# Graph network kernel: the order and the queues of the preparation's loads and clears

## The chip, the cores and the metric

The kernel runs on one core of one Trainium2 chip. The metric is the device time of one execution in microseconds (us), taken as the median of several runs. The engines are TensorE (PE), VectorE (DVE), ScalarE (ACT), GpSimd (POOL) and SyncE (SP). SP computes nothing; its program is a list of DMA issues and waits.

## The reference

Two graph layers stand one after the other on 100,000 nodes with 64 values each. A table `x` goes through a normalisation and ReLU, then through an Exphormer block (two layers of edge attention, output matrix, layer norm, feed-forward net, layer norm), is added to `x`, and goes once more through normalisation, ReLU and a third edge attention layer. Everything is float32. There are 25,000 directed edges, sorted by `dst`; the first layer pair uses them with edge attributes. Cut to what matters:

```python
h = relu(layernorm(x))
for l in range(2):                           # block 0, D = 64, 4 heads
    s = sum(K[src] * Q[dst] * E) / sqrt(16)  # per edge and head
    score = exp(clip(s, -5, 5))
    attn = segment_sum(V[src] * score, dst) / (segment_sum(score, dst) + 1e-6)
    h1 = layer_norm(h + attn @ wo + bo, g1, b1)
    h = layer_norm(h1 + relu(h1 @ w1 + b1) @ w2 + b2, g2, b2)
x = x + h
h = relu(layernorm(x))                       # block 1, one head, softmax by dst
x = x + layer_norm(h + segment_sum(attn * v[src], dst) @ o_w.T + o_b) * ln_g + ln_b
```

## The kernel before, in words

**Phases.** A node that is no edge's target needs only the node part. So the kernel has six phases: `("dense", l)` and `("edge", l)` for l = 0, 1, 2. A dense phase runs over all nodes as if they had no edges; the edge phase after it recomputes the rows that are edge targets and scatters them over the dense result. All five engines meet in a barrier after each phase. In `("dense", 0)` and `("dense", 1)` a step is a pair of units, 2048 nodes: 49 steps, each of a load of 512 KB (`X`), normalisation on DVE and ACT, matmuls on PE, and a store of 512 KB (`normed` from `N`). DVE sums and centres pair m (lines 1028 and 1038) four steps before PE finishes it. `X` has two slots, so the load of a pair waits until the pair two before it is centred (`x_centred`). Within a step SP issues the load (line 463), the store (506) and then whatever `puts(step)` gives.

**Gather.** During a dense phase POOL gathers the rows of both ends of all edges of the next edge phase: 25 units of 16 indirect DMAs (line 651) into the four slots of `GB`. SP writes a full slot to memory (`ends`, `put`, line 511) at steps 2, 3, 5, 7, 9, 11, 13, ... , 47 of the phase. POOL waits for that before it fills the slot again.

**Preparation.** Ahead of the first phase the following is made.

- DVE clears tiles (lines 912 to 926). After each group it adds 1 to `ones_set`, so SP and POOL know when the tiles they load into are clear: 1 after the index tiles, 2 after the weight tiles and `vec`, 3 after `X`.
- SP loads the edge indices (semaphore `e_loaded`, six DMAs). `src_i` and `dst_i` are 125 rows of 25 runs of 8 numbers, 3125 runs each. `prev_i` and `next_i` hold the neighbouring `dst` at each run's ends: 124 rows of 25 single numbers, 3100 runs each, and one row of 24 single numbers each.
- SP then issues 31 small loads (`w_loaded`, line 413): 23 of columns into `vec`, six of 64x64 matrices into `wtmp`, and `gain_row` and `shift_row`. POOL issues the 13 loads of the other matrices (`m_loaded`).
- DVE waits for the indices, makes `through` (`runs_ready`), and then the gather and scatter indices (`idx_ready`), on which POOL's gather waits.
- PE waits for `w_loaded`, `m_loaded` and `idx_ready`. Then PE and DVE fold the weights together (lines 1305 to 1021). At its end DVE gives the last of four counts of `prep`; ACT, DVE, SP wait for all four before the first phase.
- SP loads `X` for pairs 0 and 1 (`start_early`) after its small loads. It then writes `through` to memory as `runs` (line 612, 3200 single numbers), waits for `prep` and for the landing of `runs` (`runs_stored`), and reads `runs` back to all 68 rows of `throughT` (line 615, 850 KB). Only after that does it enter the first phase. `throughT` is read in the edge phases alone; DVE waits for `runs_loaded` ahead of `("edge", 0)`.

Of the kernel before, what the change touches and what calls it, by code (L numbers as in the profile page):

```python
# [24 lines left out]
GP = 8  # L25
# [8 lines left out]
PW = D + 4  # L34
# [76 lines left out]
def build(nc, x, src, dst, edge_attr, WQ, WK, WE, WV, WO, bO, ln1_g, ln1_b, W1, b1, W2, b2, ln2_g, ln2_b,  # L111
# [4 lines left out]
    with ctx:  # L116
# [279 lines left out]
        @block.sync  # L396
        def _(sp):

            sp.wait_ge(ones_set, 1)
            def by_unit(t):  # L400
                return t.rearrange("(u p g) -> p u g", p=EP, g=GP)

            def columns(t):
                return t.rearrange("p (u g) -> p u g", g=GP)

            sp.dma_start(columns(src_i[0:EP, :]), by_unit(src)).then_inc(e_loaded, 16)
            sp.dma_start(columns(dst_i[0:EP, :]), by_unit(dst)).then_inc(e_loaded, 16)
            sp.dma_start(prev_i[1:EP, :], by_unit(dst)[0:EP - 1, :, GP - 1]).then_inc(e_loaded, 16)
            sp.dma_start(prev_i[0:1, 1:EUNITS], by_unit(dst)[EP - 1:EP, 0:EUNITS - 1, GP - 1]).then_inc(e_loaded, 16)
            sp.dma_start(next_i[0:EP - 1, :], by_unit(dst)[1:EP, :, 0]).then_inc(e_loaded, 16)  # L410
            sp.dma_start(next_i[EP - 1:EP, 0:EUNITS - 1], by_unit(dst)[0:1, 1:EUNITS, 0]).then_inc(e_loaded, 16)
            def load(to, what):
                sp.dma_start(to, what).then_inc(w_loaded, 16)


            sp.wait_ge(ones_set, 2)
            for q in range(2):
                p = slice(64 * q, 64 * q + 64)
                for name, v in pairs:
                    k = names[f"{name}0"]  # L420
                    load(vec[p, k:k + 2], v.rearrange("l p -> p l"))
                for name, v in vectors:
                    load(col(name)[p, :], v.rearrange("(p a) -> p a", a=1))
            load(vec[:, names["fb0"]:names["fb0"] + 2], b1.rearrange("l p -> p l"))
            for k, m in enumerate((qk_w, v_w, o_w)):
                for q in range(2):
                    load(wtmp[:, k, 64 * q:64 * q + 64], m)
            load(gain_row[:, :], ln2_g[1:2, :].to_broadcast([128, D]))
            load(shift_row[:, :], ln2_b[1:2, :].to_broadcast([128, D]))

            def node_rows(t, n, parts=slice(0, 128)):
                m = parts.stop - parts.start
# [151 lines left out]
            def run(ph):  # L584
                k = PHASES.index(ph)
                if ph[0] == "edge":
                    periods(units(ph), -1, 5, edges(ph))
                else:

                    def puts(step):  # L590
                        if ph in DENSE:
                            for u, at in enumerate(put_steps(ph[1])):
                                if at == step:
                                    put(ph[1], u)

                    if ph in PAIRED:
                        periods(PAIRS, 0, 5, update(ph), puts)
                    else:
                        periods(units(ph), -1, 7, update(ph), puts)
                    if ph in DENSE:  # L600
                        for u, at in enumerate(put_steps(ph[1])):
                            if at > (PAIRS - 1 if ph in PAIRED else UNITS):
                                put(ph[1], u)
                if k + 1 < len(PHASES):
                    ahead(PHASES[k + 1])
                barrier(sp, ph)


            sp.wait_ge(ones_set, 3)
            start_early(PHASES[0], load_x)  # L610
            sp.wait_ge(runs_ready, 1)
            sp.dma_start(runs[0, :].rearrange("(u p) -> p u", p=128), through[:, :]).then_inc(runs_stored, 16)
            sp.wait_ge(prep, 4)
            sp.wait_ge(runs_stored, 16)
            sp.dma_start(throughT[:, :], runs[0:1, :].to_broadcast([PW, EUNITS * 128])).then_inc(runs_loaded, 16)
            for ph in PHASES:
                run(ph)

# [1 line left out]
        @block.gpsimd  # L620
        def _(pool):
            for c in owner["pool"]:
                pool.sem_inc(c.sem, AHEAD)
            pool.memset(ident[:, :], 0.0).then_inc(pool_set, 1)
            pool.wait_ge(pool_set, 1)
            pool.affine_select(out=ident[:, :], in_=ident[:, :], compare_op=ALU.not_equal, fill=1.0,
                               base=0, pattern=[[-1, 128]], channel_multiplier=1).then_inc(pool_set, 1)

            pool.wait_ge(ones_set, 2)
            for q in range(2):  # L630
                p = slice(64 * q, 64 * q + 64)
                for to, m in ((WKS, WK), (WVS, WV), (WQS, WQ), (WES, WE), (WOS, WO)):
                    pool.dma_start(to[p, 0:2, p], m.rearrange("l a b -> a l b")).then_inc(m_loaded, 16)
                pool.dma_start(W1S[p, :, :], W1.rearrange("l a b -> a l b")).then_inc(m_loaded, 16)
            pool.dma_start(W2S[:, :, :], W2.rearrange("l a b -> a l b")).then_inc(m_loaded, 16)
            pool.wait_ge(idx_ready, 1)
            pool.drain().then_inc(prep, 1)

            def hold(sem_, value):

                pool.wait_ge(sem_, value)
                pool.sem_inc(passed, 1)

            def gather(l):

                for u in range(EUNITS):
                    slot, turns = gather_slot(l, u)
                    if turns:
                        pool.wait_ge(ends_out[slot], 16 * turns)
                    for g in range(2 * GP):  # L650
                        pool.indirect_dma_start(out=GB[:, slot, g, :], out_offset=None, in_=table[l][:, :],  # L651
                                                in_offset=bass.IndirectOffsetOnAxis(ap=gidx[:, u, g:g + 1], axis=0)
                                                ).then_inc(gathered[slot], 16)

            def scatter(ph, u):

                w(pool, last(ph).done(ph, u))
                for g in range(GP):
                    k = u.n * GP + g
                    pool.indirect_dma_start(out=result[ph[1]][:, :],  # L660
                                            out_offset=bass.IndirectOffsetOnAxis(ap=sidx[:, k:k + 1], axis=0),
                                            in_=leaving(ph)[:, u.slot, g, :], in_offset=None,
                                            bounds_check=N - 1, oob_is_err=False).then_inc(scattered.sems[u.slot], 16)

            def stored(ph):
                for h in range(2):
                    w(pool, rows_stored.done(ph, Unit(2 * ((groups(ph) + 1 - h) // 2 - 1) + h)))

            def scattered_all(ph):
                for h in range(2):  # L670
                    pool.wait_ge(scattered.sems[h], GP * (scattered.base[ph][h] + 16 * ((EUNITS + 1 - h) // 2)))

            def norm_x(ph, u):
                g, h = 2 * GP, u.slot
                hold(*x_rstd_ready.done(ph, u))

                hold(*ends_in_psum.before(ph, u))
                pool.tensor_tensor(out=N0[:, h, :, :], in0=XM[:, h, :, :],  # L678
                                   in1=st0[:, h, 3, :].unsqueeze(2).to_broadcast([128, g, D]), op=ALU.mult
                                   ).then_inc(x_normed.sem, 1)  # L680

            def edges(ph):
                def body(at):
                    if ph in RAW:
                        for u in at(2):
                            norm_x(ph, u)
                    for u in at(-3):
                        scatter(ph, u)
                return body

            for ph in PHASES:
                if ph[0] == "dense":
                    gather(ph[1])
                if ph[0] == "edge":
                    stored(("dense", ph[1]))
                    periods(EUNITS, -3, 2, edges(ph))
                    scattered_all(ph)
                barrier(pool, ph)
# [3 lines left out]
        def _(act):  # L702
            act.add_instruction(mybir.InstLoadActFuncSet(name=nc.get_next_instruction_name(), act_func_set_id=LN_EXP_SET,
                                                         engine=mybir.EngineType.Activation))
            for c in owner["act"]:
                act.sem_inc(c.sem, AHEAD)
            act.drain().then_inc(prep, 1)
            act.wait_ge(prep, 4)

# [185 lines left out]
        def _(dve):  # L895
# [21 lines left out]
                dve.memset(t[:, :, :], 0.0)  # L917
            dve.memset(vec[:, :], 0.0)
            chain(dve.drain())
            dve.memset(X[:, :, :, :], 0.0)  # L920
            chain(dve.drain())
            for t in (EA, S, N0, X2, PAY):
                dve.memset(t[:, :, :, :], 0.0)
            for t in (first, carryT, *heads):
                dve.memset(t[:, :], 0.0)
            chain(dve.drain())
            dve.memset(eps_col, EPS)
# [640 lines left out]
```

## Time and profile before

| | us |
|---|---|
| median of 3 runs | 3003.6 (3002.55 to 3004.01) |
| the profiled execution: its own time | 3007.01 |
| the profiled execution: span | 3005.2 |
| PE busy in the span | 2378.5 (79%) |
| DVE busy | 2328.9 (77%) |
| ACT busy | 1966.2 (65%) |
| POOL busy | 1962.5 (65%) |

Times of the trace count from the span's start. A row of the timeline begins with its start and its length. "SPq" is the time that an issue takes on SP, not the transfer; the landing shows in who waits for it. The views read are the chain that ended last (shares and pieces in order of time), the timelines of SP, DVE and POOL in the first 130 us and at the end of the first phase, the list of waits, and the table of stretches with DMA share and GB/s.

### The profile page before, as it was taken

How to read it: one execution, taken by the hardware profiler on the slowest of the kernel's cores; microseconds unless marked ns; L12 is line 12 of the kernel's file. 1: busy time of each engine (PE TensorE's matmuls, PEld its weight loads, DVE VectorE, ACT ScalarE, POOL GpSimd, SP SyncE). 2: the span in 40 equal slices, each digit the busy share in tenths (PEclk: the TensorE clock that was granted, in tenths of full speed). 3: DMA queues.
4: the chain of work that ended last, by engine and by line, in shares of the span. 5: the costliest groups of instructions: out<-in, count | busy, mean ns of one | idle time of the engine just before them, and what ended most of it. 6: DMA issues, size and time to landing. Idle time of an engine off the chain costs nothing.

```text
span 3005.2 us, 33079 instructions
## 1 busy us (share of the span) xinstructions
PE 2378.5 (79%) x10005; PEld 1088.2 (36%) x10005; DVE 2328.9 (77%) x3281; ACT 1966.2 (65%) x3798; POOL 1962.5 (65%) x1869
## 2 busy tenths in 40 slices
PE   0899999958888859999997788884777775177773
PEld 0333333324444423333332444441333332044442
DVE  4888888858999638888886576773999997289993
ACT  0899999945666548888886455552788886145552
POOL 5677777604777767777772155555777777547776
PEclk9999999979999979999998899997999999588887
DMA  5344444321221026665564222220677776222210
GB/s 60 110 144 150 150 143 139 126 96 60 67 68 60 21 87 197 194 199 190 192 197 142 73 85 85 76 72 29 204 233 235 231 230 197 74 66 71 79 60 29
DMA packets 190186, 369.71 MB, mean 123 GB/s; under 512 B 60334, under 2 KB 66742, under 8 KB 189942
## 3 DMA queue, kind: packets, MB, share of 16 engines
q1 hardware_dynamic: 131994, 310.68, 30.7%
q0 software_dynamic: 58016, 56.92, 9.0%
q8 instruction: 82, 1.34, 0.2%
q14 instruction: 94, 0.77, 0.1%
HBM read 234.34 MB, written 135.80 MB: 123 GB/s over the span
## 4 chain that ended last, share of the span: by engine, by line
PE 50%; DVE 16%; POOL 13%; issue 9%; ACT 7%; DMA 3%; SPq 1%; POOLq 1%; DVEq 0%; ACTq 0%
POOL GB L651 13%; PE banks L1391 8%; PE banks L1383 8%; PE banks L1402 7%; PE banks L1398 6%; PE banks L1410 4%; PE banks L1356 3%; PE banks L1346 3%; PE banks L1324 3%; PE banks L1506 2%; PE banks L1372 2%; PE banks L1374 1%; DVE S L1238 1%; DVE NT L1073 1%; DVE T L1129 1%
## 5 line engine op out<-in xcount | busy, mean ns | idle before, releaser
L651 POOL DMA_INDIRECT GB<-in_x_dram,gidx x400 | 424.0, 1060 | 155.1 <-issue 141.1
L651 POOL DMA_INDIRECT GB<-normed,gidx x400 | 395.3, 988 | 130.9 <-issue 121.7
L651 POOL DMA_INDIRECT GB<-x,gidx x400 | 378.7, 947 | 130.8 <-issue 121.6
L1383 PE MATMUL banks<-SQ,mean 128*128 128x512 f32 x738 | 415.1, 644 | 6.3 <-ACT SQ L725 3.5
L660 POOL DMA_INDIRECT x<-OUT,sidx x200 | 214.1, 1070 | 277.3 <-DVE OUT L1113 222.0
L737 ACT ACTIVATE HID<-banks,vec 128x512 f32<-128x512 f32 x492 | 309.4, 680 | 69.7 <-PE banks L1391 63.1
L1073 DVE SCALAR_TENSOR_TENSOR NT<-banks,vec,R 128x512 f32<-128x512 f32 x369 | 274.8, 745 | 68.2 <-ACT R L732 68.1
L1324 PE MATMUL banks<-ident,N 128*128 128x128 f32 x992 | 148.1, 285 | 222.9 <-POOL N L678 102.7
L1391 PE MATMUL banks<-NT,w 64*128 64x512 f32 x984 | 281.4, 647 | 38.6 <-DVE N L1096 38.1
L713 ACT ACTIVATE SQ<-XM 128x1024 f32<-128x1024 f32 (+1 forms) x197 | 166.9, 847 | 204.2 <-DVE XM L1038 202.0
L725 ACT ACTIVATE SQ<-banks,vec 128x512 f32<-128x512 f32 x369 | 241.2, 685 | 85.7 <-PE banks L1374 54.6
L730 ACT ACTIVATE LG<-banks,vec 128x512 f32<-128x512 f32 x369 | 252.4, 684 | 60.6 <-PE banks L1383 54.9
L1410 PEld LDWEIGHTS banks<-ident,ZT 128*128 128x128 f32 x1476 | 158.0, 140 | 330.0 <-issue 162.5
L1410 PE MATMUL banks<-ident,ZT 128*128 128x128 f32 x1476 | 239.3, 285 | 47.8 <-ACT ZT L752 37.5
L1028 DVE TENSOR_REDUCE st<-X 128x16 f32<-128x1024 f32 (+1 forms) x197 | 186.1, 944 | 116.9 <-DMA X<-ends 82.3
L660 POOL DMA_INDIRECT normed<-N,sidx x200 | 227.6, 1138 | 65.4 <-issue 56.8
L1402 PE MATMUL banks<-HID,w 128*64 128x512 f32 x984 | 267.1, 621 | 0.2
L1398 PE MATMUL banks<-NT,center 128*128 128x512 f32 x492 | 254.7, 599 | 2.6 <-ACT HID L737 2.6
L660 POOL DMA_INDIRECT out_dram<-OUT,sidx x200 | 218.0, 1090 | 59.1 <-issue 58.8
L732 ACT ACTIVATE R<-LG 128x512 f32<-128x512 f32 x369 | 232.6, 630 | 11.7
L678 POOL TENSOR_TENSOR N<-XM,st 128x1024 f32<-128x1024 f32 x50 | 95.9, 1918 | 210.0 <-ACT st L721 163.8
L1088 DVE TENSOR_REDUCE st<-SQ 128x8 f32<-128x512 f32 x246 | 168.2, 684 | 82.7 <-ACT SQ L757 76.7
(155 smaller groups left out, 4779.6 us busy)
## 6 DMA issues: line engine op xcount, KB each, us to landing
X<-x SPq DMA_DIRECT2D x194, 256.0 KB
X<-in_x_dram SPq DMA_DIRECT2D x96, 512.0 KB
ends<-GB SPq DMA_DIRECT2D x75, 512.0 KB, 4.7
X<-ends SPq DMA_DIRECT2D x50, 512.0 KB
out_dram<-OUT SPq DMA_DIRECT2D x97, 256.0 KB
normed<-N SPq DMA_DIRECT2D x48, 512.0 KB
N<-normed SPq DMA_DIRECT2D x48, 512.0 KB
x<-OUT SPq DMA_DIRECT2D x48, 512.0 KB
```

The lines of the kernel that those rows point to most:

```text
L651: pool.indirect_dma_start(out=GB[:, slot, g, :], out_offset=None, in_=table[l][:, :], in_offset=bass.IndirectOffsetOnAxis(ap=gidx[:, u, g: ...
L660: pool.indirect_dma_start(out=result[ph[1]][:, :], out_offset=bass.IndirectOffsetOnAxis(ap=sidx[:, k:k + 1], axis=0), in_=leaving(ph)[:, u ...
L725: act.activation(SQ1[:, u.slot, :], in_centre(ph, u), ACT.Square, bias=shift1(ph)).then_inc(centred_squared.sem, 1)
L730: act.activation(LG1[:, u.slot, :], in_variance(ph, u), ACT.Ln, bias=eps_col).then_inc(variance_logged.sem, 1)
L737: ins = act.activation(HID[:, q, :], in_hidden(ph, q), ACT.Relu, bias=col(f"fb{ph[1]}"), scale=1.0)
L1073: dve.scalar_tensor_tensor(out=NT[:, h, :], in0=in_centre(ph, u), scalar=shift1(ph), in1=R1[:, h, :], op0=ALU.add, op1=ALU.mult).then_inc( ...
L1324: ins = pe.transpose(to[:, 128 * j:128 * j + 128], rows[:, h, g0 + 2 * j:g0 + 2 * j + 2, :].rearrange("p g d -> p (g d)"), ident[:, :])
L1383: pe.matmul(in_variance(ph, u), mean[:, :], SQ1[:, u.slot, :], start=True, stop=True).then_inc(variance_ready.sem, 1)
L1391: pe.matmul(in_hidden(ph, q), w_1[ph[1]][p, :], NT[p, u.slot, :], start=True, stop=True).then_inc(hidden_in_psum[q].sem, 1)
L1398: pe.matmul(in_net(ph), center_1[ph[1]][:, :], NT[:, u.slot, :], start=True, stop=True)
L1402: ins = pe.matmul(in_net(ph)[p, :], w_2[ph[1]][:, :], HID[:, q, :], start=False, stop=True, skip_group_check=True)
L1410: ins = pe.transpose(psN[:, 128 * j:128 * j + 128], ZT[:, u.slot, j, :], ident[:, :])
```

## The change

SP issues the loads of `X` for pairs 0 and 1 first of all, before `ones_set`; `X` is no longer cleared. `dst_i` and `src_i` stay on SP; the four loads for `prev_i` and `next_i` go to ACT. Of the 31 small loads 18 stay on SP and 13 go to ACT. The clears of `S`, `N0`, `X2` and `PAY` are dropped, that of `carryT` goes from DVE to POOL. `throughT` is loaded at step 12 of `("dense", 0)`, and SP no longer waits for `runs` ahead of the phase.

```diff
         def _(sp):
-            sp.wait_ge(ones_set, 1)
...
+            for k in range(2):
+                sp.dma_start(X[:, k, :, :], x[k * 2 * ROWS:(k + 1) * 2 * ROWS, :].rearrange("(p g) d -> p g d", g=2 * GP)
+                             ).then_inc(x_loaded.sems[k], 16)
+            sp.wait_ge(ones_set, 1)
+            sp.dma_start(columns(dst_i[0:EP, :]), by_unit(dst)).then_inc(e_loaded, 16)
             sp.dma_start(columns(src_i[0:EP, :]), by_unit(src)).then_inc(e_loaded, 16)
-            sp.dma_start(columns(dst_i[0:EP, :]), by_unit(dst)).then_inc(e_loaded, 16)
-            sp.dma_start(prev_i[1:EP, :], by_unit(dst)[0:EP - 1, :, GP - 1]).then_inc(e_loaded, 16)
...
             sp.wait_ge(ones_set, 2)
-            for q in range(2):
...
+            for name, v in vectors:
+                for q in range(2):
+                    sp.dma_start(col(name)[64 * q:64 * q + 64, :], v.rearrange("(p a) -> p a", a=1)).then_inc(w_loaded, 16)
...
                     def puts(step):
+                        if ph == ("dense", 0) and step == 12:
+                            sp.wait_ge(runs_stored, 16)
+                            sp.dma_start(throughT[:, :], runs[0:1, :].to_broadcast([PW, EUNITS * 128])
+                                ).then_inc(runs_loaded, 16)
...
-            sp.wait_ge(ones_set, 3)
-            start_early(PHASES[0], load_x)
+            for k in range(2):
+                early.append((load_x, k))
             sp.wait_ge(runs_ready, 1)
             sp.dma_start(runs[0, :].rearrange("(u p) -> p u", p=128), through[:, :]).then_inc(runs_stored, 16)
             sp.wait_ge(prep, 4)
-            sp.wait_ge(runs_stored, 16)
-            sp.dma_start(throughT[:, :], runs[0:1, :].to_broadcast([PW, EUNITS * 128])).then_inc(runs_loaded, 16)
...
+            pool.memset(carryT[:, :], 0.0)
             pool.wait_ge(idx_ready, 1)
             pool.drain().then_inc(prep, 1)
...
+            grid = dst.rearrange("(u p g) -> p u g", p=EP, g=GP)
+            act.wait_ge(ones_set, 1)
+            act.dma_start(prev_i[1:EP, :], grid[0:EP - 1, :, GP - 1]).then_inc(e_loaded, 16)
+            act.dma_start(next_i[0:EP - 1, :], grid[1:EP, :, 0]).then_inc(e_loaded, 16)
...
+            act.wait_ge(ones_set, 2)
+            for name, v in pairs:
+                for q in range(2):
+                    k = names[f"{name}0"]
+                    act.dma_start(vec[64 * q:64 * q + 64, k:k + 2], v.rearrange("l p -> p l")).then_inc(w_loaded, 16)
...
             act.drain().then_inc(prep, 1)
             act.wait_ge(prep, 4)
...
-            dve.memset(X[:, :, :, :], 0.0)
-            chain(dve.drain())
-            for t in (EA, S, N0, X2, PAY):
-                dve.memset(t[:, :, :, :], 0.0)
-            for t in (first, carryT, *heads):
+            dve.memset(EA[:, :, :, :], 0.0)
+            for t in (first, *heads):
```

SP's program around the end of its small loads and the start of the first phase reads, before:

```order
L413 DMA gain_row<-in_L_gnn_ln_g_dram 128x64
L413 DMA shift_row<-in_L_gnn_ln_b_dram 128x64
L463 DMA X<-in_x_dram 128x1024 x2
L612 DMA runs<-through 128x25x1
L615 DMA throughT<-runs 68x3200
L463 DMA X<-in_x_dram 128x1024 x4
L506 DMA normed<-N 128x1024
```

The same place after the change, where the loads of pairs 0 and 1 and of `throughT` are gone:

```order
L418 DMA gain_row<-in_L_gnn_ln_g_dram 128x64
L419 DMA shift_row<-in_L_gnn_ln_b_dram 128x64
L606 DMA runs<-through 128x25x1 [waits runs_ready]
L453 DMA X<-in_x_dram 128x1024 [waits x_centred,prep]
L453 DMA X<-in_x_dram 128x1024 [waits x_centred] x3
L496 DMA normed<-N 128x1024 [waits out_normed]
```

What moved: nothing stands any more between the store of `runs` and the load of pair 2 but the waits for `prep` and `x_centred`.

ACT's program after the change begins as follows; before, its table load was followed directly by the first square (`SQ<-XM`):

```order
L696 ACT_TABLE_LOAD
L702 DMA prev_i<-in_dst_dram 124x25x1 [waits ones_set]
L703 DMA next_i<-in_dst_dram 124x25x1
L704 DMA prev_i<-in_dst_dram 1x24x1
L705 DMA next_i<-in_dst_dram 1x24x1
L710 DMA vec<-in_L_gnn_bO_dram 64x2x1 [waits ones_set]
L710 DMA vec<-in_L_gnn_bO_dram 64x2x1
```

What moved: 17 of the 37 index and small loads are issued by ACT, four of them index loads.

The place in SP's program of the first phase where `throughT` now stands, steps 12 and 13:

```order
L453 DMA X<-in_x_dram 128x1024 [waits x_centred]
L496 DMA normed<-N 128x1024 [waits out_normed]
L583 DMA throughT<-runs 68x3200 [waits runs_stored]
L453 DMA X<-in_x_dram 128x1024 [waits x_centred]
L496 DMA normed<-N 128x1024 [waits out_normed]
L501 DMA ends<-GB 128x1024 [waits gathered2]
```

What moved: the 850 KB load stands behind the load of pair 17 and the store of pair 12, and ahead of the load of pair 18.

## Rows read from the trace of the kernel before

**Rows 1.** Chain that ended last, in order of time: start, us, what; 40 to 100.

```profile
44.23 18.05 DMA runs<-through
...
62.67 17.26 DMA X<-in_x_dram
...
79.95 1.23 DVE st L1028
```

**Rows 2.** Timeline of SP's queue, 0 to 45 us: start, us, issue.

```profile
3.46 0.39 SPq L406 DMA_DIRECT2D src_i<-in_src_dram  x1
3.90 3.97 SPq L407 DMA_DIRECT2D dst_i<-in_dst_dram  x1
7.91 4.35 SPq L408 DMA_DIRECT2D prev_i<-in_dst_dram  x1
12.30 5.70 SPq L409 DMA_DIRECT2D prev_i<-in_dst_dram  x1
18.04 0.45 SPq L410 DMA_DIRECT2D next_i<-in_dst_dram  x1
18.55 4.87 SPq L411 DMA_DIRECT2D next_i<-in_dst_dram  x1
23.46 0.71 SPq L413 DMA_DIRECT2D vec<-in_L_gnn_bO_dram  x1
...
42.81 0.43 SPq L413 DMA_DIRECT2D shift_row<-in_L_gnn_ln_b_dram  x1
43.36 0.82 SPq L463 DMA_DIRECT2D X<-in_x_dram  x2
```

**Rows 3.** Timeline of DVE, 0 to 130 us: start, us, instruction, idle before it.

```profile
16.41 2.67 DVE L925 MEMSET carryT<- 68x3133 f32 x1 [0.60 <-issue]
...
24.82 0.27 DVE L942 CAST dst_f<-dst_i 128x200 f32<-128x200 int32 x1 [4.15 <-DMA next_i<-in_dst_dram]
...
28.19 0.18 DVE L957 COPY through<-head 128x25 f32<-128x25 f32 x1
...
31.25 0.36 DVE L974 CAST gidx<-dst_f 128x200 int32<-128x200 f32 x1
48.71 0.22 DVE L983 COPY w_v<-banks 64x64 f32<-64x64 f32 x1 [17.10 <-PE banks L1305]
...
57.09 1.22 DVE L1028 TENSOR_REDUCE st<-X 128x16 f32<-128x1024 f32 x1 [0.19 <-DVEq L1022]
...
66.77 0.69 DVE L1065 COPY HT<-banks 128x512 f32<-128x512 f32 x1
```

**Rows 4.** Waits, 0 to 130 us: total, times, longest.

```profile
PE banks L1305 <- DMA shift_row<-in_L_gnn_ln_b_dram: 48.0, 1, 48.0
```

**Rows 5.** Stretches: length, busy us by engine, PE clock, DMA share, GB/s.

```profile
20.00:22.00 2.00, 0.00 (x0) 0.00 (x0) 0.52 (x2) 0.00 (x0) 0.00 (x0) 1.00 0.38 3
...
76.00:78.00 2.00, 0.00 (x0) 0.00 (x0) 0.00 (x0) 0.00 (x0) 1.39 (x3) 1.00 0.33 102
```

**Rows 6.** First dense phase: a stretch, two load issues, the sum of a loaded pair.

```profile
200.00:300.00 100.00, 100.00 (x443) 38.56 (x442) 89.35 (x110) 95.52 (x192) 77.99 (x73) 1.00 0.45 145
...
106.03 0.44 SPq L463 DMA_DIRECT2D X<-in_x_dram  x1
...
117.03 0.43 SPq L463 DMA_DIRECT2D X<-in_x_dram  x1
...
119.73 1.21 DVE L1028 TENSOR_REDUCE st<-X 128x16 f32<-128x1024 f32 x1
```

**Rows 7.** Timelines of POOL and SP: last weight load, the gather, the last put.

```profile
13.04 0.85 POOL L635 DMA_DIRECT2D w<-in_L_gnn_W_dram  x1
...
132.23 0.94 POOL L651 DMA_INDIRECT GB<-in_x_dram,gidx  x1 [14.07 <-DMA ends<-GB]
...
592.13 0.94 POOL L651 DMA_INDIRECT GB<-in_x_dram,gidx  x1 [0.30 <-issue]
...
621.97 0.43 SPq L511 DMA_DIRECT2D ends<-GB  x1
```

More of the change, by code:

```diff
@@ L404, in columns @@
                 return t.rearrange("p (u g) -> p u g", g=GP)
-            sp.dma_start(columns(src_i[0:EP, :]), by_unit(src)).then_inc(e_loaded, 16)
-            sp.dma_start(columns(dst_i[0:EP, :]), by_unit(dst)).then_inc(e_loaded, 16)
-            sp.dma_start(prev_i[1:EP, :], by_unit(dst)[0:EP - 1, :, GP - 1]).then_inc(e_loaded, 16)
-            sp.dma_start(prev_i[0:1, 1:EUNITS], by_unit(dst)[EP - 1:EP, 0:EUNITS - 1, GP - 1]).then_inc(e_loaded, 16)
-            sp.dma_start(next_i[0:EP - 1, :], by_unit(dst)[1:EP, :, 0]).then_inc(e_loaded, 16)
@@ L411, in _ @@
-            sp.dma_start(next_i[EP - 1:EP, 0:EUNITS - 1], by_unit(dst)[0:1, 1:EUNITS, 0]).then_inc(e_loaded, 16)
-            def load(to, what):
-                sp.dma_start(to, what).then_inc(w_loaded, 16)
-            sp.wait_ge(ones_set, 2)
-            for q in range(2):
[L418 to L423, printed above, removed]
@@ L424, in _ @@
-            load(vec[:, names["fb0"]:names["fb0"] + 2], b1.rearrange("l p -> p l"))
+            for k in range(2):
[3 more added lines that the diff above has]
+            sp.dma_start(columns(dst_i[0:EP, :]), by_unit(dst)).then_inc(e_loaded, 16)
+            sp.dma_start(columns(src_i[0:EP, :]), by_unit(src)).then_inc(e_loaded, 16)
@@ L425, in _ @@
+            sp.wait_ge(ones_set, 2)
+            for name, v in vectors:
+                for q in range(2):
+                    sp.dma_start(col(name)[64 * q:64 * q + 64, :], v.rearrange("(p a) -> p a", a=1)).then_inc(w_loaded, 16)
             for k, m in enumerate((qk_w, v_w, o_w)):
                 for q in range(2):
-                    load(wtmp[:, k, 64 * q:64 * q + 64], m)
-            load(gain_row[:, :], ln2_g[1:2, :].to_broadcast([128, D]))
-            load(shift_row[:, :], ln2_b[1:2, :].to_broadcast([128, D]))
+                    sp.dma_start(wtmp[:, k, 64 * q:64 * q + 64], m).then_inc(w_loaded, 16)
@@ L431, in node_rows @@
+            sp.dma_start(gain_row[:, :], ln2_g[1:2, :].to_broadcast([128, D])).then_inc(w_loaded, 16)
+            sp.dma_start(shift_row[:, :], ln2_b[1:2, :].to_broadcast([128, D])).then_inc(w_loaded, 16)
             def node_rows(t, n, parts=slice(0, 128)):
@@ L706, in _ @@
                 act.sem_inc(c.sem, AHEAD)
+            grid = dst.rearrange("(u p g) -> p u g", p=EP, g=GP)
+            act.wait_ge(ones_set, 1)
+            act.dma_start(prev_i[1:EP, :], grid[0:EP - 1, :, GP - 1]).then_inc(e_loaded, 16)
+            act.dma_start(next_i[0:EP - 1, :], grid[1:EP, :, 0]).then_inc(e_loaded, 16)
+            act.dma_start(prev_i[0:1, 1:EUNITS], grid[EP - 1:EP, 0:EUNITS - 1, GP - 1]).then_inc(e_loaded, 16)
+            act.dma_start(next_i[EP - 1:EP, 0:EUNITS - 1], grid[0:1, 1:EUNITS, 0]).then_inc(e_loaded, 16)
+            act.wait_ge(ones_set, 2)
[3 more added lines that the diff above has]
+                    act.dma_start(vec[64 * q:64 * q + 64, k:k + 2], v.rearrange("l p -> p l")).then_inc(w_loaded, 16)
+            act.dma_start(vec[:, names["fb0"]:names["fb0"] + 2], b1.rearrange("l p -> p l")).then_inc(w_loaded, 16)
             act.drain().then_inc(prep, 1)
```

## The prediction

> **What bounds the kernel now.** I read the shares of the chain that ended last first: they name matmul lines of the phases, and the preparation is no line among them, for it runs once. The change touches only what lies before and inside the first dense phase, so I turned to the chain in order of time and to the timelines of its first 130 us. The reader is to see there that before 80 us no compute engine sets the pace. Two DMA waits follow each other directly: 18.05 us from the issue of the store of `runs` to its landing, and 17.26 us from the issue of the load of pair 2, which goes out behind `throughT`, to DVE's sum of it at 79.95 [rows 1]. Ahead of these stands SP's queue: four index loads of over 3000 runs each hold it from 3.46 to 23.4, and the 31 small loads from 23.46 to 43.24, which is 0.64 us each [rows 2]. PE's first matmul waits for the last of them until 48.0 [rows 4]. After 80 us the first phase is bound by PE, which is busy for 100.00 of 100 us [rows 6], and steps last 11.0 us (117.03 less 106.03, the same rows). So a microsecond taken from the start moves the whole phase by one, if the steps still find their data.
>
> **The clears: nothing.** DVE drops `X`, `S`, `N0`, `X2`, `PAY` and `carryT`. The last of these ends at 19.1, and DVE then idles 4.15 us until the indices are there at 24.82 [rows 3]. The cover is the index load; if it became short enough (below 8 us, when the remaining clears end), the clears would have cost something, and now they don't. POOL's clear of `carryT` is not in the trace. DVE needs 2.67 us for it [rows 3]; between that and four times as much POOL would end it at 17 to 25 us, since its weight loads end at 13.9 [rows 7]. `idx_ready`, on which POOL waits next, comes at 31.6 [rows 3]. Cost nothing; if the indices came 8 us sooner and POOL took four times as long, 1 us of gather start, which is not on the path.
>
> **The wait for pair 2: 12.5 us less.** In the first phase DVE reaches the end of its second step at 67.46 (66.77 and 0.69, [rows 3]) and idles until 79.95 [rows 1]: 12.49 us. After the change the load of pair 2 is issued as soon as pair 0 is centred, some 2.5 us after DVE's start of the phase, and is wanted 10.4 us after that start (67.46 less 57.09, [rows 3]). That leaves 7.9 us for 512 KB. Pairs 0 and 1, 1 MB, were issued at 43.36 and 43.76 and had to be there by 57.09, which bounds a load only at 13.7 us; a load in steady state has 13.7 us too (106.03 to 119.73, [rows 6]). The steady 145 GB/s [rows 6] would move 512 KB in 3.6 us. The store of `runs` lies ahead of it in the queue: by its 18.05 us [rows 1], from an issue near 33.4, it lands at 51.5 at the latest, when the load, issued near 48.6, has 8 us to its use at 56.5. So the stall goes in full. At worst 3 us of it stay; a gain beyond it is excluded, since DVE's next instruction was ready at 67.46.
>
> **The index and small loads.** This sets when PE may start. Call that time P; it is 48.0 now [rows 4], and DVE's first sum of the phase follows at 57.09 [rows 3], 9.1 us later, through PE and DVE work that the change leaves alone. Pairs 0 and 1 have landed long before. How far P falls depends on what limits the loads of many short runs.
>
> An issue behind such a load stands until the load's runs are nearly all handed out: 3.97 us behind `src_i` with 3125 runs, 5.70 behind `prev_i` and 4.87 behind `next_i` with 3100 [rows 2]. The first and the last of these had nothing beside them for most of their time (POOL's weight loads came at 5.8 to 13.9), and yet fewer runs took longer. Also, while `next_i` alone is moving, the DMA share is 0.38, which is 6 of 16 engines, at 3 GB/s [rows 5]. Bytes are no limit here; a few DMA engines are kept full by short runs.
>
> By the Trainium skill ("DMA: Bandwidth & Descriptors", section on why a DMA increments its semaphore by 16), a DMA spreads over the largest number up to 16 that divides its slowest dimension, from the lowest engine up: 5 engines for 125 rows, 4 for 124. That makes 625 and 775 runs for each engine, a ratio of 1.24, and the trace has 4.87 to 3.97, 1.23; it agrees. By the same page ("Issuing engines are not separate DMA queues") the loads of SP and ACT run on the same engines, and two issuers save issue time alone.
>
> From the rows I take the case in which both queues share one limit. The index loads then need together what they need now, 20 us (3.46 to 23.4), and end no sooner; `X` moves at their start, 1 MB at the 145 GB/s to some twice that, 3.6 to 7 us, and part of that falls before 3.46, so I add 1 and take out the 1 us that is lost now between the last two [rows 2]. SP's pair of index loads is shorter than ACT's, so SP is free first, at about 22, ACT at about 24.5. Then the small loads run in parallel: SP 18 of 0.64, 11.5 us, to 33.5; ACT 13 of 0.64 and 0.9 for two one-row loads, 9.2 us, to 33.7. Before, all 31 took 19.8. The last landing came 4.8 us after its issue (48.0 less 43.24), with 1 MB of `X` right behind it; without that I take 3.5. P is 33.5 and 3.5, 37.0. The indices are there at about 25.5 and `idx_ready` 6.8 us later (31.6 less 24.82, [rows 3]), 32.3, before P. So P falls by 11.0. The bounds: at 4.8 for the landing and issues that the two queues lengthen for each other by half, P is 43 and the fall 5; with the two queues fully side by side, P is 30 (the second rival).
>
> **throughT at step 12: nothing, at most 4 us.** It is issued just behind the load of pair 17, 10.6 us ahead of that of pair 18. Its 850 KB beside two `X` loads took at most 17.26 us [rows 1], and at 76 to 78, when the `X` loads were mostly in, 102 GB/s went at a DMA share of 0.33 [rows 5]: again few engines, with gathers beside. So it is done by 17.3, and pair 18, issued at 10.6, has a share on those engines behind it. 17.3 and 3.6 are 20.9; pair 18 is wanted 13.7 us after its issue, at 24.3 on the same clock. It fits with 3.4 us to spare. If the short-handed engines give gathers and stores more, a step may wait 4 us once, since the next load has again a full step.
>
> **Gather and end of the phase: nothing.** POOL's gather stood 14.07 us for the first put and ended at 593.1 [rows 7]; its pace after is 1.37 us for each of 336 (132.23 to 592.13). Puts now come 23.5 us earlier, so that wait is gone and the gather ends near 579 whatever the indices do. The last put, at 621.97, moves to 598.5; it wants the gather's last rows and finds them 19 us old. The phase end moves in full.
>
> **Sum.** 12.5 and 11.0 are 23.5 us. The profiled span of 3005.2 becomes 2981.7; with the 1.8 us around it 2983.5. The profiled execution was 3.4 us over the median, so the median becomes 3003.6 less 23.5, **2980.1**.
>
> **Rivals.** First rival, shared issue as well: the two issuers' small loads serialise, 31 of 0.64 from 24.5 are 19.8, P is 44.3 and 3.5, 47.8. For it: nothing in the trace has two hardware queues at work. Against: POOL's 13 weight loads went out beside SP's without stretching each other much (4.35 against 3.97). Gain 12.5, time 2991. Second rival, queues side by side: the limit belongs to a queue, not to the DMA engines. SP is done with the indices by about 15, `X` ahead included (7 and 8.3), ACT at 3.5 and 11.4, 15 as well; small loads end at 26.5, P is 30.0, `idx_ready` 23.5, gain 12.5 and 18.0, 30.5, time 2973. For it: at a share of 0.38 most of the DMA time is free [rows 5], so a second queue may find room. Against: the 1.23 above. The page of the skill speaks against it. Third rival, slower: `throughT` holds the engines that carry part of every `X` load, and the load of pair 18 and the next come late while the small loads on ACT bring nothing. To be slower, the first phase must lose over 12.5 us at steps 18 to 20. If the 17.3 us came on top of two loads in turn, less the slack of 3.4 each, it would be 27.8 us and P unchanged: 3003.6 less 12.5 plus 27.8 is 3019. It decides where the loss passes what the start gains. Against: before, one such load delayed one pair only. Fourth, the change doesn't do what it says: the load of pair 2 still waits, behind the store of `runs`, and takes its 12.5 us; gain 11, time 2993.
>
> **Chances.** Forecast, one shared limit with parallel issues: 0.52, 2976 to 2985. Side by side: 0.27, 2970 to 2976. Serial issue: 0.10, 2989 to 2993. Pair 2 still late: 0.07. Slower: 0.02; the remaining 0.02 is no change. The range from 2970 to 2990 holds the first two and half of the third, over 0.8. Of this kernel about 0.2%, 6 us, can be told from no change. Faster by more than that 0.95, within it 0.03, slower 0.02.
>
> **What would show it.** In the profile after: DVE's idle time ahead of the third sum of `X` is gone (12.5 us, line 1028); PE's first matmul is at 37; the cast of `dst_f` is at about 25.5 if the limit is shared, at 17 if not; SP's first small load is issued near 22 or near 15; small issues stay at 0.64 us on both queues. Steps 17 to 20 stay 11.0 us long. POOL has no wait for `ends`. All later phases keep their lengths. The forecast is wrong if the cast moves much, or if a wait on `X` shows near step 18.

## The result, and the profile after

| us | before | after |
|---|---|---|
| median of 6 runs | 3004.59 | 2993.24 |
| the profiled execution: span | 3005.2 | 2994.7 |
| PE's first matmul | 48.0 | 41.6 |
| DVE's first sum of the first phase | 57.1 | 50.5 |
| DVE's third sum | 80.0 | 60.8 |
| first load of the first edge phase issued | 629.0 | 622.2 |

The change makes the kernel faster by 11.4 us; the ratio is 0.9962, with a 95% interval of 0.9950 to 0.9975. I had forecast 2980, in a range of 2970 to 2990. The sign was right and the time lies outside the range: half of the forecast gain is missing. The profiled execution of the changed kernel took 2996.46 us, the longest of its six (2990.66 to 2996.46), so the losses read below from its trace are those of a long execution. The start of the first phase came 19.1 us earlier (third sum), and its end only 6.8 us.

The chain that ended last, of the kernel after, in order of time (start, us, what):

```profile
4.07 10.43 ACTq L703
14.53 8.34 ACTq L704
...
31.72 9.85 DMA vec<-in_L_gnn_b_dram
41.61 0.60 PE banks L1307 x3
...
50.47 1.23 DVE st L1030
...
60.84 1.14 DVE st L1030
```

It answers to [rows 1] and [rows 4]. The two waits of 18.05 and 17.26 us are gone from the start. What PE waits for is now a load issued by ACT. ACT issues the last small load from 31.72 to 32.34, earlier than the 33.7 that I had worked out for the end of the issue. But it lands 9.85 us after the issue began, which is 9.2 after it ended. `shift_row` before, counted the same two ways, took 5.2 and 4.8.

The queue of SP, of the kernel after (start, us, issue):

```profile
3.84 7.67 SPq L410 DMA_DIRECT2D src_i<-in_src_dram  x1
11.56 8.84 SPq L414 DMA_DIRECT2D vec<-in_L_gnn_qk_b_dram  x2
...
30.69 0.45 SPq L419 DMA_DIRECT2D shift_row<-in_L_gnn_ln_b_dram  x1
31.18 0.60 SPq L606 DMA_DIRECT2D runs<-through  x1
53.05 19.36 SPq L453 DMA_DIRECT2D X<-in_x_dram  x4
...
220.21 0.32 SPq L496 DMA_DIRECT2D normed<-N  x1
220.57 0.33 SPq L583 DMA_DIRECT2D throughT<-runs  x1
220.95 0.34 SPq L453 DMA_DIRECT2D X<-in_x_dram  x1
231.20 0.32 SPq L496 DMA_DIRECT2D normed<-N  x1
...
251.03 0.32 SPq L496 DMA_DIRECT2D normed<-N  x1
...
263.56 0.32 SPq L496 DMA_DIRECT2D normed<-N  x1
```

Against [rows 2]: an issue behind an index load stands for 7.7 to 10.4 us (the 8.84 holds two issues, of which the second took some 0.6), where with one queue it stood 4 to 5.7. So with two queues at work each goes at about half the pace. The store of `runs` goes out at 31.18, half a microsecond ahead of ACT's last small load. And in step 12 the load of pair 18 follows `throughT` by 0.38 us, not by 10.6. From one store to the next, the step after that takes 19.8 us and the one behind it 12.5, where 11.0 is the rule: 8.8 and 1.5, together 10.4 us lost.

The waits of DVE up to 640 us, of the kernel after (total, times, longest), and the table of stretches (length, busy us of PE, PE's weight loads, DVE, ACT and POOL, granted clock, DMA share, GB/s):

```profile
DVE dst_f L944 <- DMA next_i<-in_dst_dram: 16.7, 1, 16.7
...
DVE st L1030 <- DMA X<-in_x_dram: 7.7, 1, 7.7
```

```profile
34.00:36.00 2.00, 0.00 (x0) 0.00 (x0) 0.00 (x0) 0.00 (x0) 1.69 (x2) 1.00 2.08 6
...
228.00:230.00 2.00, 2.00 (x8) 0.50 (x8) 1.75 (x3) 1.97 (x5) 1.70 (x2) 1.00 0.35 94
...
238.00:240.00 2.00, 0.00 (x0) 0.00 (x0) 0.00 (x0) 0.07 (x1) 1.70 (x2) 1.00 0.41 115
240.00:242.00 2.00, 0.00 (x0) 0.00 (x0) 0.00 (x0) 0.00 (x0) 1.39 (x3) 0.53 0.32 115
242.00:244.00 2.00, 0.03 (x2) 0.03 (x2) 1.97 (x3) 0.00 (x0) 1.62 (x2) 0.50 0.30 93
```

At 34 to 36 the single numbers of `runs` are on their way: the DMA share is 2.08 and only 6 GB/s move. A share above 1 can't be a part of the 16 engines at work, so it must count packets that overlap in time. The prediction's reading of 0.38 as 6 of 16 engines is therefore not safe. At 228 to 230 `throughT` runs at a share of 0.35, as in [rows 5].

The wait on `X` costs twice, as the timeline of PE shows:

```profile
243.97 2.08 PE L1393 MATMUL banks<-NT,w 64*128 64x512 f32 x4 [7.29 <-DVE NT L1075]
...
250.94 1.13 PE L1393 MATMUL banks<-NT,w 64*128 64x512 f32 x4
```

PE is idle for 7.3 us. In that time its granted clock falls from 1.00 to 0.50 (1.2 GHz), and it stays there until about 250, so that four matmuls take 2.08 us in place of 1.13. Those 6.3 us of work at half the clock cost 3.1 more. That is how a wait of 7.7 becomes a loss of 10.4.

### The profile page after: what moved, and what is told of

Read it like the earlier page. It is cut to its first block, busy times and chain, and to the rows that moved or that the text cites. A ratio compares the mean times of both kernels' runs of the same rounds, so it can differ in the third digit from the quotient of the medians.

```text
span 2994.7 us, 33072 instructions
## 1 busy us (share of the span) xinstructions
PE 2381.6 (80%) x10005; PEld 1087.7 (36%) x10005; DVE 2317.1 (77%) x3275; ACT 1968.0 (66%) x3798; POOL 1963.8 (66%) x1870
## 4 chain that ended last, share of the span: by engine, by line
PE 50%; DVE 15%; POOL 14%; issue 9%; ACT 6%; DMA 3%; ACTq 1%; POOLq 1%; DVEq 0%; SPq 0%
POOL GB L644 13%; PE banks L1393 8%; PE banks L1385 8%; PE banks L1404 7%; PE banks L1400 6%; PE banks L1412 4%; PE banks L1358 3%; PE banks L1348 3%; PE banks L1326 2%; PE banks L1508 2%; PE banks L1374 1%; DVE NT L1075 1%; PE banks L1376 1%; DVE st L1090 1%; DVE S L1240 1%
```

## Experiments

In each, theory A is the one I held by then. "The changed kernel" measured 2993.24 (6 runs), and 2991.24 (4 runs, 2989.3 to 2994.5) when run again. In the trace of that second measurement PE starts at 41.5, the last small load lands after 9.66 us and the wait on `X` is 5.9, with 7.8 us lost in the two steps. So part of the 10.4 belongs to the one execution that was profiled first.

**throughT in 64 and 4 rows.** DVE then waits for 32 counts of `runs_loaded` in place of 16.

```diff
-    sp.dma_start(throughT[:, :], runs[0:1, :].to_broadcast([PW, EUNITS * 128])).then_inc(runs_loaded, 16)
+    for p in (slice(0, 64), slice(64, PW)):
+        sp.dma_start(throughT[p, :], runs[0:1, :].to_broadcast([p.stop - p.start, EUNITS * 128])).then_inc(runs_loaded, 16)
```

> The changed kernel, with the load of throughT cut in two, 64 rows and 4 rows, at the same place in step 12. Theory A, a 68-row load goes to 4 DMA engines and holds the part of the next X load that uses them: 64 rows spread over 16, the 850 KB go at some 200 GB/s and more, in about 4 us, the X load behind it lands in time, the 7.7 us wait of DVE and the 10.4 us of steps 13 and 14 go; median near 2983. Theory B, the broadcast from one row or the bytes themselves set its length whatever the engines: the X load still lands 21 us after its issue, median unchanged near 2993.

Median 2985.24, ratio to before 0.9939 (0.9922 to 0.9955). SP's queue in this kernel:

```profile
218.80 0.32 SPq L496 DMA_DIRECT2D normed<-N  x1
219.16 1.25 SPq L584 DMA_DIRECT2D throughT<-runs  x2
220.45 0.34 SPq L453 DMA_DIRECT2D X<-in_x_dram  x1
229.79 0.32 SPq L496 DMA_DIRECT2D normed<-N  x1
```

Its steps stay 11.0 us long (218.80 to 229.79, and the next store is at 240.78); DVE has no wait on `X` in the phase. The same bytes at the same place, as 64 and 4 rows, cost nothing that can be seen in the steps. This is theory A. The median fell by 8.0 us (6.0 against 2991.24), less than the 10.4 of the profiled execution.

**Control: 34 and 34 rows.** The same edit with `slice(0, 34), slice(34, PW)`.

> The changed kernel, with throughT cut into two loads of 34 rows at the same place: a control for the cut into 64 and 4. Theory A, the number of rows sets how many DMA engines a load uses, and 34 rows use fewer (2) than 68 (4): each half takes as long as the whole took or longer, the X load behind them lands after 30 us or more in place of 16 to 21, DVE waits 15 to 35 us near step 13, median 3000 to 3020. Theory B, it was the cutting into two issues that helped: the X load lands in time, median near 2985 as with 64 and 4.

Median 2998.47, ratio 0.9981 (0.9971 to 0.9990). The load of pair 18 in the chain, and DVE's wait for it:

```profile
221.57 24.91 DMA X<-in_x_dram
```

```profile
DVE st L1031 <- DMA X<-in_x_dram: 11.9, 1, 11.9
```

So cutting as such does not help; the row count of the pieces decides. But the size was wrong: the load landed after 24.9 us, not after 30 or more, the wait was 11.9, not 15 or more, and the median lies below the expected 3000. Between 226 and 232 us the DMA engines move 69 to 76 GB/s here, and 92 to 108 with the 68 rows whole, so the load in two halves is slower, though it does not take twice as long. Why was not pursued.

**throughT behind the load of pair 17.** It is issued between the `X` load and the store of step 12, so a whole step passes before the next `X` load. That is the place that my prediction believed it had. The issue in `puts` is gone.

```diff
                         for m in at(5):
                             load_x(ph, m)
+                            if ph == ("dense", 0) and m.n == 17:
+                                sp.wait_ge(runs_stored, 16)
+                                sp.dma_start(throughT[:, :], runs[0:1, :].to_broadcast([PW, EUNITS * 128])
+                                    ).then_inc(runs_loaded, 16)
```

> The changed kernel, with throughT issued whole between the X load and the store of step 12, so that a full step (10.6 us) passes before the next X load; before that it stood directly ahead of one. Theory A, only the place in the queue is wrong: the X load behind it has 24 us from the issue of throughT and needs 21.5, no wait, 10.4 us less than the changed kernel, near 2983. Theory B, the transfer is too long for any place: a wait of at least 3 us stays, above 2988.

Median 2986.92, ratio 0.9942 (0.9925 to 0.9958). DVE's wait:

```profile
DVE st L1030 <- DMA X<-in_x_dram: 0.3, 1, 0.3
```

This is theory A again, as 0.3 us of waiting are left: the place of `throughT` was the fault. But the `X` load behind it landed 23.7 us after the issue of `throughT` (211.92 to 235.6), not 21.5. So even at that place no slack was left, where the prediction had 3.4 us. The median is 6.3 us below 2993.24, and not 10.4; PE also started 0.7 us later in this trace (42.3).

**The store of runs held.**

```diff
             sp.wait_ge(runs_ready, 1)
+            sp.wait_ge(w_loaded, 16 * N_W)
             sp.dma_start(runs[0, :].rearrange("(u p) -> p u", p=128), through[:, :]).then_inc(runs_stored, 16)
```

> The changed kernel, with SP waiting for w_loaded before it stores runs (3200 single numbers). Theory A, the last small load on ACT, 9.9 us from issue to landing, queues on the DMA engines behind the store of runs: it lands 2.5 to 3.5 us after its issue at 31.7, PE starts at 34.5 to 35.5 in place of 41.6, median 6 to 7 us less, near 2987. Theory B, a load from ACT's queue lands late by itself: PE starts at 41.6 as before, median unchanged.

Median 2984.88, ratio 0.9932 (0.9916 to 0.9949). The chain in this kernel:

```profile
31.77 3.05 DMA vec<-in_L_gnn_b_dram
34.87 0.59 PE banks L1308 x3
```

The same load, issued at the same time, lands after 3.05 us in place of 9.85, and PE starts 6.7 us earlier. The late landing came from the store of `runs`, 3200 single numbers from another queue. This is theory A. The wait on `X` behind `throughT` is still there (6.4 us).

**Index loads cut at row 112.** Each of the four large index loads becomes two, of 112 and of 13 (or 12) rows; DVE waits for 160 in place of 96.

```diff
+            for t, v in ((dst_i, dst), (src_i, src)):
+                for a, b in ((0, 112), (112, EP)):
+                    sp.dma_start(columns(t[a:b, :]), by_unit(v)[a:b]).then_inc(e_loaded, 16)
```

> The changed kernel, with each of the four large index loads cut at row 112, so that 112 rows spread over 16 DMA engines and 12 or 13 rows over as many. Theory A, the loads are bound by the 4 or 5 engines that the 124 and 125 rows use: 12450 runs over 16 engines need 5 to 7 us in place of 20, DVE's cast of dst_f moves from 25.2 to about 11, the small loads end near 18 to 20, PE starts at 28 to 31 (the store of runs still in the way), median 10 to 13 us less, near 2981. Theory B, the rate is set where the runs are made out, 1.3 to 1.7 ns each whatever the engines: the cast stays at 25, median unchanged.

Median 2979.55, ratio 0.9913 (0.9896 to 0.9929). The waits of DVE and of PE, and a stretch while the indices load:

```profile
DVE dst_f L947 <- DMA next_i<-in_dst_dram: 10.6, 1, 10.6
```

```profile
PE banks L1310 <- DMA vec<-in_L_gnn_b_dram: 28.5, 1, 28.5
```

```profile
8.00:10.00 2.00, 0.00 (x0) 0.00 (x0) 0.39 (x2) 0.00 (x0) 2.00 (x4) 1.00 1.51 57
```

PE starts 13.1 us earlier, within what theory A said. But the cast of `dst_f` comes at 19.1, not near 11: 12,450 runs from 3.5 to 19.1 are 1.25 ns each, where they took 1.74 in the changed kernel (until 25.15) and 1.6 before (20 us). The DMA share went from 0.56 in the same stretch of the changed kernel to 1.51. So the shape of the loads was the first limit (a control with the cut at another row was not run), and a second one stands close behind it; which one is open. The gain came mostly from the issuers, which were free at 9.9 (SP) and at 13.5 (ACT) in place of some 20.4 and 23.7. The rest is a shorter landing:

```profile
21.49 6.97 DMA vec<-in_L_gnn_b_dram
```

```profile
22.72 0.38 SPq L607 DMA_DIRECT2D runs<-through  x1
```

Here the store of `runs` goes out 1.2 us behind the last small load, and not ahead of it. The load still takes 6.97 us, so a store just behind it delays it too, though less than one ahead of it (9.85).

**All three together**: 64 and 4 rows, the store held, index loads cut.

> The changed kernel with three edits at once: throughT as 64 and 4 rows, the store of runs held until w_loaded, the index loads cut at row 112. Theory A, the three losses are separate: the stall at step 13 goes (10.4 us); the small loads end at 22 and land 3 us later, so idx_ready, near 26, becomes what PE waits for; PE starts near 26.5 in place of 41.6 (15 us). Median 2993 less 25, 2968. Theory B, an earlier start is taken back by the next wait (the load of pair 2, wanted near 46, behind the store of runs, or the gather): a wait on X appears in the first 60 us, and the median stays above 2974.

Median 2970.45, ratio 0.9884 (0.9868 to 0.9901): faster than both kernels, by 34 us and by 23. The waits of PE and DVE in its start:

```profile
PE banks L1312 <- DVEq L982: 26.4, 1, 26.4
```

```profile
DVE st L1035 <- DMA X<-in_x_dram: 0.4, 1, 0.4
```

PE now waits for the gather indices (`idx_ready`), at 26.4, and no longer for a load. 22.8 us of the expected 25 came, counted from 2993.24, and 20.8 from 2991.24. Part of the 25 was the 10.4 of the one profiled execution.

**All index and small loads on SP**: the changed kernel with ACT's 17 loads given back.

```diff
-            act.dma_start(prev_i[1:EP, :], grid[0:EP - 1, :, GP - 1]).then_inc(e_loaded, 16)
+            sp.dma_start(prev_i[1:EP, :], grid[0:EP - 1, :, GP - 1]).then_inc(e_loaded, 16)
...
-                    act.dma_start(vec[64 * q:64 * q + 64, k:k + 2], v.rearrange("l p -> p l")).then_inc(w_loaded, 16)
+                    sp.dma_start(vec[64 * q:64 * q + 64, k:k + 2], v.rearrange("l p -> p l")).then_inc(w_loaded, 16)
```

> The changed kernel with the 17 loads of ACT given back to SP, in front of SP's own small loads; X first, fewer clears and step 12 stay. Theory A, the split over two issuers saves issue time of small loads alone: dst_f is cast at 25 to 26 as before, the small loads end near 43.5 in place of 32.3, PE starts near 48, median 6 us above the changed kernel, 2999. Theory B, the second queue also speeds the index loads: the cast comes later than 27, at 30 or more, and the median is above 3003.

Median 2999.68, ratio 0.9983 (0.9973 to 0.9993). DVE's wait for the indices and PE's for the small loads:

```profile
DVE dst_f L942 <- DMA next_i<-in_dst_dram: 17.3, 1, 17.3
```

```profile
PE banks L1305 <- DMA shift_row<-in_L_gnn_ln_b_dram: 48.0, 1, 48.0
```

The cast is at 25.84, against 25.15 with the split: 0.7 us. PE's start is back at 48.0. So the second issuer is worth 6.4 us of PE's start. It is the balance of two larger numbers: the last small load is issued at 44.01 with one issuer and at 31.72 with two, 12.3 us earlier, but it lands after 3.92 us with one and after 9.85 with two, which takes 5.9 back.

**Step 12 alone**: the kernel before, with only `throughT` moved.

> The kernel before, with throughT loaded at step 12 of the first phase and no wait for runs ahead of it; all else as before. Theory A, this part takes out the 12.5 us wait for pair 2 and puts 10.4 us in at step 13: the load of pair 2 is issued at 60 and may stand up to 3 us behind the store of runs, which lands at 62.3, so about 1 us less than before or the same, 3002 to 3005. Theory B, the wait at step 13 belongs to the shifted gather of the changed kernel: no wait on X near step 13, median near 2993.

Median 3001.41, ratio 0.9987 (0.9977 to 0.9997). DVE's wait on `X`:

```profile
DVE st L1030 <- DMA X<-in_x_dram: 6.2, 1, 6.2
```

DVE's third sum comes at 67.2 in place of 80.0, and the wait is back near step 13 (the next store comes 18.3 us after the last, in place of 11.0). The median lies 0.6 us below what theory A gave, and theory B is out. The move by itself is worth 3 us.

**Clears back on DVE** (`S`, `N0`, `X2`, `PAY`, `carryT`).

> The changed kernel with the clears of S, N0, X2, PAY and carryT back on DVE (that of X stays out). Theory A, clears are hidden behind the index loads: they end near 19 where DVE waits until 25, median as the changed kernel, 2993. Theory B, clears of tiles slow the loads that land beside them: PE starts 1 us later or more, median 2995 or more.

Median 2990.61 (9 runs), ratio 0.9958 (0.9946 to 0.9969), so no slower than the changed kernel. PE starts at 41.5, as with the clears gone. One of the nine executions took 3003.13, the others 2987.8 to 2994.5. The clears are hidden.

**First rows not first**: the loads of pairs 0 and 1 between `shift_row` and the store of `runs`.

> The changed kernel, with the loads of pairs 0 and 1 behind the small loads on SP, as they stood before. Theory A, first rows first buys nothing by itself: they are wanted at 50, land near 36 here, and the index loads end a few tenths sooner; PE's start moves by less than 1.5 us, median as the changed kernel within 2 us. Theory B, 1 MB of X beside the last small loads holds them back: PE starts 2 us or more later, median 2995 or more.

Median 2988.76 (4 runs, 2987.1 to 2991.2), ratio 0.9948 (0.9931 to 0.9964). PE's wait:

```profile
PE banks L1307 <- DMA vec<-in_L_gnn_b_dram: 37.3, 1, 37.3
```

Neither theory: PE starts 4.2 us earlier than in the changed kernel. The two issues put the store of `runs` 0.6 us later, so that it follows ACT's last small load by 0.75 us (it was 0.54 ahead), and that load lands after 6.26 us in place of 9.85. That this is the cause agrees with the run that held the store and with the run of the cut index loads, but was not tested apart. The median is lower than that of the changed kernel beside it (2991.24) by 2.5 us, within the spread of the runs. Loading the first rows first bought nothing, and brought the store of `runs` nearer to the last small load.

## Why the prediction was wrong

I take it by its own steps.

- **What bounds the start**: right. The rows of the start had the two DMA waits and the issue of small loads, and all gains came from there. No later phase changed its length by more than 1 us up to 2600 us; in the last one the two profiled spans differ by 3 us more, which I leave unexplained. Without these 3 us the profiled pair differs by 7.6, where the medians differ by 11.4; the terms below are those of the profiled pair.
- **Clears, 0**: right. POOL's clear of `carryT` took 2.84 us and ended at 16.6, 17 us before POOL's next work.
- **Wait for pair 2, 12.5 us**: right. The third sum moved from 79.95 to 60.84, of which 6.6 is DVE's earlier start.
- **Index loads share one limit**: right. I had the cast of `dst_f` at 25.5; it came at 25.15. By the Trainium skill ("DMA: Bandwidth & Descriptors", "Issuing engines are not separate DMA queues") a second issuer saves issue time alone, and for the index loads this trace agrees: 25.15 with two issuers, 25.84 with one.
- **The small loads, P at 37.0**: the step that failed is the 3.5 us for the last landing. The issue ended at 32.3, better than 33.7. The landing took 9.2 us from there, and P was 41.6. I had looked at what stood behind the last load in one queue, and had taken away the 1 MB of `X`; I had not asked what the other queue issues at that moment. With the store of `runs` held the landing took 2.4, counted the same way. My upper bound for it, 4.8, was too low as well, and the bound of 43 for P adds up to 44 on SP's side (22, 17.3 and 4.8). The gain was 6.4 in place of 11.0. Moving the `X` loads to the front is part of this: with them behind the small loads P was 37.3.
- **throughT at step 12, 0 and at most 4 us**: the step that failed most. "Some 10.6 us ahead of that of pair 18" was read wrong. Within a step SP issues load, store, `throughT`; but the next step's load waits only for a centring that is long done, so it follows the store at once. The load at 106.03 in [rows 6] came right behind the store that SP issued at 105.66, and the listing of SP's program has `throughT` directly ahead of that load. The length that I gave to both, 20.9 us, came near (21.06 measured); against the 13.7 that the load has it leaves a wait of 7.2, and 7.7 came. That it fits so well is in part luck, as other executions had 16.3 to 20.6. PE's clock then made 10.4 of the 7.7. My sign for this was a wait near step 18; it came at step 13, in which the load of pair 18 is issued.
- **Gather**: right. POOL's wait for `ends` is gone, and its last gather is issued at 579.07.
- **Rivals**: the third held the mechanism that came, a late `X` load behind `throughT`, but I priced it only for the case in which two loads in turn are late, and gave it 0.02. One late load inside the forecast, 23.5 less 10.4 and less 4.6, is 8.5, which would have been 2995. The fourth rival gave 2993, the time that was measured, and the first 2991. Neither happened: the wait for pair 2 is gone, and the small loads of the two queues were issued side by side at some 0.64 us each. That the number agrees is chance.

The sum as it should have been: 12.5 for pair 2, 6.4 for PE's start, less 10.4 at step 13. That is 8.5. The first steps took 1.6 us longer than before until the first store. Two pairs of matmuls (`SQ` with `mean`) took 2.04 and 2.04 us there, where they took 1.40 and 1.10 before and 1.23 and 1.10 in the run with the clears back. The table of stretches has a granted clock of 1.00 for all of them, so the cause stays open. With this loss 6.9 is left, and the first phase ended 6.8 us earlier.

## What to carry to other kernels

Before a long transfer is called hidden, list the queue as it is issued: what follows it at once, and when that is needed. A load in the "next step" may be issued in the same microsecond. Two queues share the DMA engines, so what one issues decides when the other's last small load lands; hold a transfer of many single numbers until what someone waits for has landed, whether it would go out just ahead of it or just behind it. And look at the number of rows: 64 and 4 rows instead of 68 took a stall out of the kernel, and the steps stayed 11.0 us long.

## What the hardware showed that I had not expected

- A load of 128 rows of 8 bytes lands 3.05 us after its issue, and 9.85 us after it when 3200 single numbers go out beside it from another queue; the DMA share was then 2.08 at 6 GB/s. With the store 0.75 and 1.2 us behind it the load took 6.26 and 6.97.
- The load of pair 18 landed 16.3 to 21.1 us after its issue in eight traces with the same order of `throughT` and `X`, and the wait on it was 2.9 to 7.7 us; two traces of the changed kernel itself have 21.06 and 19.29. Such a stall is no fixed price. By the rule of the Trainium skill ("DMA: Bandwidth & Descriptors", section on why a DMA increments its semaphore by 16) 68 rows come to 4 DMA engines, 64 rows to 16 and 34 rows to 2. The runs agree in their order, 64 before 68 before 34 rows, and not in proportion: 24.9 us for two halves of 34.
- Cutting the loads of 12,450 short runs at row 112 raised the DMA share from 0.56 to 1.51, and took the time for each run only from 1.74 to 1.25 ns.
